# A transformer block with routed experts: the gate's inverse in its own buffer, and the first rows listed ahead of a norm

## The edit

The inverse of the gate rows is written to a buffer of its own, the scratch row `rows[:, b, 3, :]`, behind each batch's modulation, instead of in place in the first attention; the division reads it there. On VectorE, `records(0, 0)` comes ahead of `second_norm(0, 1)`. On TensorE, `ranks(0, 0)` comes ahead of the third of batch 1's key-value tiles instead of behind it.

```diff
+        inverse_gate = [rows[:, b, 3, :] for b in range(B)]
...
                 V.sem_inc(gb_ready, 1)
+                V.reciprocal(inverse_gate[b], gb[:, b, :])
...
                     tile_step(b, i)
-                    if b == 0 and i == 3:
-
-                        dve.wait_ge(gb_stored, 16)
-                        link(V.reciprocal(gate_rows, gate_rows))
                     if i == GT + 2:
                         divide(b, 0)
...
-                                gb[:, b, :].unsqueeze(1).unsqueeze(1).broadcast_to(shape), ALU.mult).then_inc(divided, 1)
+                                inverse_gate[b].unsqueeze(1).unsqueeze(1).broadcast_to(shape), ALU.mult).then_inc(divided, 1)
...
             attend(0)
             choose(0, 0)
+            records(0, 0)
             second_norm(0, 1)
-            records(0, 0)
             choose(0, 1)
...
             attend(0)
             turn_h2(0, 0)
             route(0, 0)
-            for i in range(GT - 1):
+            for i in range(GT - 2):
                 tile(1, i)
             ranks(0, 0)
+            tile(1, GT - 2)
             turn_h2(0, 1)
             route(0, 1)
             tile(1, GT - 1)
```

## What the kernel has to compute

```python
ga = (2 * (ga >= 0) - 1) * jnp.maximum(jnp.abs(ga), 0.25)
gb = (2 * (gb >= 0) - 1) * jnp.maximum(jnp.abs(gb), 0.25)
h = _layernorm(x) * (1 + ca) + sa
x = x + ga * attention(h, w_qkv, w_proj, b_proj)      # 8 heads, relu(q), relu(k)
h = _layernorm(x) * (1 + cb) + sb
# experts: sigmoid scores; the best 4 of 8 groups; the best 6 experts in them
# routed = sum over the 6 of score * down_e(silu(gate_e(h)) * up_e(h))
x = x + gb * (routed(h) + shared(h))
```

## Baseline

| What | Value |
|---|---|
| median of 3 runs | 521.53 us (520.57 to 522.17) |
| profiled execution | 520.88 us, span in the profile 519.1 us |
| TensorE matmul busy | 458.1 us (88%) |
| VectorE busy | 240.5 us (46%) |
| GpSimd busy | 288.2 us (56%) |
| chain that ended last | TensorE 82%, DMA 6%, VectorE 5%, issue 3% |
| TensorE busy and granted clock, 60 to 80 us | 16.26 of 20 us, 1.00 |
| the same, 80 to 100 us | 18.78 of 20 us, 0.76 |
| the same, 100 to 120 us | 16.95 of 20 us, 0.99 |
| the same, whole span | mean clock 0.945 |

### Profiler output for the unedited kernel

One profiled execution on the slowest core, in us unless ns is written; L12 is line 12 of the kernel. 1 busy time (PEld: TensorE's weight loads), 2 busy tenths in 40 slices (PEclk: granted clock), 3 DMA queues, 4 the chain that ended last, 5 costly groups with the idle time before them and its releaser, 6 DMA issues.

```text
span 519.1 us, 9613 instructions
## 1 busy us (share of the span) xinstructions
PE 458.1 (88%) x1994; PEld 317.8 (61%) x1995; DVE 240.5 (46%) x981; ACT 174.5 (34%) x429; POOL 288.2 (56%) x258
## 2 busy tenths in 40 slices
PE   5799889898799999999999999999999999998600
PEld 4354655546537456577777777777777777775400
DVE  1924687925888272133444444434444443433102
ACT  2222232221132221243444444434444444443200
POOL 1500811377777777755665656565566665565630
PEclk9999897899978999999999999999999999999755
DMA  7999511133348899956667666666776647565398
GB/s 276 343 333 370 212 42 41 49 117 133 130 159 240 286 294 332 350 161 109 101 113 119 104 101 116 116 102 96 123 118 103 112 90 110 89 104 77 39 260 245
DMA packets 86193, 83.25 MB, mean 160 GB/s; under 512 B 22329, under 2 KB 80155, under 8 KB 86172
## 3 DMA queue, kind: packets, MB, share of 16 engines
q1 hardware_dynamic: 63708, 50.49, 33.8%
q0 software_dynamic: 20160, 30.43, 30.9%
q10 hardware_dynamic: 2304, 2.10, 1.2%
HBM read 43.13 MB, written 40.90 MB: 162 GB/s over the span
## 4 chain that ended last, share of the span: by engine, by line
PE 82%; DMA 6%; DVE 5%; issue 3%; ACT 2%; POOL 1%; SPq 0%; DVEq 0%; POOLq 0%; ACTq 0%
PE bank L1491 24%; PE bank L1510 17%; PE bank L1405 8%; PE bank L1305 6%; PE bank L1484 5%; PE bank L1416 4%; PE bank L1501 4%; PE bank L1291 3%; DMA gate_up<-token_sums 3%; PE bank L1207 2%; PE bank L1378 2%; DMA token_sums<-tok_buf,dest 2%; DMA XH<-in_L_attn_x 1%; PE bank L1239 1%; PE bank L1343 1%
## 5 line engine op out<-in xcount | busy, mean ns | idle before, releaser
L609 POOL DMA_INDIRECT token_sums<-tok_buf,dest x104 | 161.4, 1552 | 104.9 <-ACT tok_buf L802 66.1
L1491 PE MATMUL bank<-gate_up,tok_buf 128*128 x416 | 141.7, 463 | 0.4 <-DVE tok_buf L1154 0.4
L579 POOL DMA_INDIRECT pair_rows<-XH,rows_i x96 | 95.4, 993 | 44.2 <-issue 28.7
L1510 PE MATMUL bank<-down,tok_buf 88*128 x416 | 109.0, 385 | 0.0
L1491 PEld LDWEIGHTS bank<-gate_up,tok_buf 128*128 128x128 f32 x416 | 78.8, 191 | 29.8 <-issue 2.3
L1154 DVE COPY tok_buf<-bank 128x256 f32<-128x256 f32 x104 | 44.1, 424 | 101.7 <-PE bank L1484 101.1
L802 ACT ACTIVATE tok_buf<-bank,tok_buf 128x256 f32<-128x256 f32 x104 | 49.2, 473 | 82.2 <-POOLq L608 58.9
L1510 PEld LDWEIGHTS bank<-down,tok_buf 88*128 88x128 f32 x416 | 70.7, 190 | 7.6 <-issue 0.2
L787 ACT ACTIVATE tok_buf<-bank 128x176 f32<-128x176 f32 x104 | 32.9, 316 | 50.2 <-PE bank L1491 49.5
L1484 PEld LDWEIGHTS bank<-ident,tok_buf 128*128 128x128 f32 x208 | 27.5, 142 | 34.6 <-issue 26.2
L793 ACT ACTIVATE tok_buf<-bank 88x256 f32<-88x256 f32 x104 | 39.4, 379 | 18.2 <-PE bank L1501 10.0
(11 more groups left out here) (165 smaller groups left out, 440.6 us busy)
## 6 DMA issues: line engine op xcount, KB each, us to landing
tok_buf<-pair_rows SPq DMA_DIRECT2D x104, 128.0 KB
gate_up<-in_L_ffn_gate_w SPq DMA_DIRECT2D x8, 704.0 KB, 8.4
gate_up<-in_L_ffn_up_w SPq DMA_DIRECT2D x8, 704.0 KB, 8.9
down<-in_L_ffn_down_w SPq DMA_DIRECT2D x2, 2816.0 KB
pair_rows<-sh_rows SPq DMA_DIRECT2D x1, 5120.0 KB, 19.2
XH<-in_L_attn_x SPq DMA_DIRECT2D x4, 512.0 KB, 9.8
gate_up<-token_sums SPq DMA_DIRECT2D x4, 512.0 KB, 5.5
gate_up<-token_sums POOLq DMA_DIRECT2D x4, 512.0 KB, 9.9
```

Source lines behind the costliest of these rows:

```text
L579: nc.gpsimd.indirect_dma_start(out=pair_rows, out_offset=bass.IndirectOffsetOnAxis(ap=rows_i[:, t, k:k + 1], axis=0), in_=XH[:, t, :], in_ ...
L609: nc.gpsimd.indirect_dma_start(out=token_sums[c % 2], out_offset=bass.IndirectOffsetOnAxis(ap=dest[:, c:c + 1], axis=0), in_=yw[:, c, :], ...
L1491: last = mm(banks[1 + c % 2][:, 0:M2], xT[:, c % 2, k, :], gate_up[:, bass.ds(e * (KC * M2) + k * M2, M2)], start=k == 0, stop=k == KC - 1)
L1510: last = mm(banks[4 + c % 2][:, 0:C], aT[0:KD, c % 2, m, :], down[0:KD, bass.ds(e * C + m * E * C, C)], start=m == 0, stop=m == 1)
```

## Measured

Run time went up by 1.3%.

| | Before | After |
|---|---|---|
| median of 6 runs | 521.60 us (520.57 to 522.75) | 528.61 us (526.60 to 530.93) |
| ratio | 1 | 1.0131, 95% interval 1.0099 to 1.0163 |
| span in the profile | 519.1 us | 525.7 us |
| mean granted clock | 0.945 | 0.938 |

The account below looks back on a forecast made before the run. TensorE, issuing in order, was taken to bound the stage, so VectorE's lateness in releasing it counts. Sum: 521.53 + 5.25 - 0.15 = 526.6 us; forecast 526.4 us, 8 times in 10 between 523.8 and 528.8, slower 0.88.

Parts of the forecast that it names:

- The delay of the norm: Ahead of tiles 4 to 7's norm, VectorE waits 1.63 us for ranks, spends 3.62 us on records: 5.25 us later.
- The delay passes through: On TensorE, one key-value tile is all there is for the gap, so the 5.25 us reach everything behind it.
- The reciprocal: Inverse moved behind the modulation: half falls into VectorE's idle time, half delays copies about 1.03 us; gain about 0.15 us.
- The clock: Behind TensorE's longer gap, the low-clock stretch may lengthen, costing up to 2 us more; not in the sum.
- GpSimd's earlier start: GpSimd dispatches some 1.7 us earlier, buying nothing: it must stop at batch 1's second deviation, which follows the later attention.
- The way to be not slower: Shorter attention keeps all 3.32 us and full clock behind the gap returns some 2 us: about 521.5 us.

## Review

### Why the prediction was right in its mechanism, and short by one term

**The main cause.** The kernel is 1.3% slower (521.60 to 528.61 us) because VectorE now works on the records of tiles 0 to 3 (the row numbers for their dispatch) before it normalises tiles 4 to 7, and TensorE, which bounds this stage and works through its list in order, can turn no tile that isn't normalised. With the order alone changed, and the inverse left where it was, the kernel ran at 1.0122 of the time before (95% interval 1.0081 to 1.0163); with VectorE's order alone put back, and all the rest of the change kept, at 0.9989 (0.9960 to 1.0017).

**The delay of the norm, predicted 5.25 us: right.** The prediction had VectorE wait 1.63 us for the ranks and work 3.62 us on the records; it waited 1.98 us and worked 3.53 us, and the norm started 5.49 us later, counted from the start of the choice. With half of the records put back behind the norm it started 3.42 us later than in the kernel before, and the kernel ran at 1.0054.

**The delay passes through: right.** The prediction said that one key-value tile is all that TensorE has for the gap. TensorE stood 3.80 us behind that tile, and it started to turn the tiles 5.16 us later, counted from the start of the first choice.

**The reciprocal, predicted 0.15 us of gain: not contradicted, and too small to be measured.** With the inverse moved alone the kernel ran at 0.9999 (0.9966 to 1.0031, which is 1.7 us to either side). The half of it that was made behind the second modulation took 1.75 us (estimated 1.66) and delayed the copies ahead of the first attention by 0.90 us (predicted 1.03). In one profile the attention gave 1.27 us back and in another 0.03, where TensorE's granted clock at its start was 0.64 against 0.76 before. In the kernel before, TensorE stood only 1.18 us for a reciprocal that held VectorE for 3.32 us; it had other work meanwhile.

**The clock: the term that was mis-sized.** The prediction allowed up to 2 us for slower matmuls behind the gap, but left them out of its sum and chose 526.4 us, 2.2 us below the 528.61 measured. The stretch from the norm's start to the next choice grew by 1.94 us (7.38 to 9.32), for the most part because the matmuls of the scores, those with the router, took 3.60 us and not 1.94. With it the sum is 528.5 us, by the terms as predicted. That this comes within 0.1 us of the measured time is partly luck: stretches that the change does not touch differ by 2 us from profile to profile. The range of 523.8 to 528.8 had room for the term, and the time lies 0.2 us inside its upper end.

The reason given for it, the longer gap, is at most a part: with four matmuls put into the gap whose result nothing reads, which left 0.38 us of it, the scores still took 3.58 us, and the kernel ran at 1.0110. With eight they took 1.94 us, but those ran 2.9 us past the gap. The traces show a matter of order in time. In the kernel before the clock fell at 97.0 us, right behind the scores; in the kernel after it fell inside the gap, over 4 us ahead of them, and with four matmuls in the gap just as they started. What sets the moment at which the clock falls stays open. The Trainium skill ("TensorE: Matmul & The Clock Gate", "Why this matters for your kernels") advises against idle gaps between bursts of matmuls; here taking the gap away was not enough. The same page ("What's actually happening") says that one kernel's count of slow matmuls varies from run to run with the phase of the clock gate. The traces agree: the four matmuls of the first queries, which are the same in all eight kernels and lie ahead of anything that the edits touch, took 5.10 to 6.75 us in the eight profiles.

**GpSimd's earlier start, predicted to buy nothing: right.** The dispatch of the first rows began 1.87 us earlier (1.7 predicted), and GpSimd then waited 11.15 us, against 1.68 before, for the statistics of the second batch, which came later with the attention.

**The way to be not slower** that the prediction named asked for the attention to keep all 3.32 us, and for some 2 us back from the clock. Neither came: the attention kept 1.27 us at most, ahead of which 0.90 us had been lost, and the clock took time.

### What to carry to other kernels

When two pieces of work on an engine are swapped, ask for each which engine waits for it, and whether that engine bounds the stage: here rows for a dispatch that had time to spare were listed ahead of a norm that the bounding engine needed next, and it cost 5.5 us at once. A step that waits for another engine's answer (here the ranks) belongs behind independent work, which covers the wait; put in front, it exposes the wait as well as itself (1.98 and 3.53 us here). An instruction that is long and lies in the chain of waits can still be worth almost nothing, if the bounding engine has other work of its own for that time: estimate its gain from the gap on that engine (1.18 us), not from its length (3.32 us). Here even that gain did not show in the time, as half of the reciprocal delayed other work where it was put.

### What the runs showed of the hardware

- A VectorE reciprocal of 128x256 took 1.75 us and of 128x512 3.32 us, where products and sums of 128x256 took 0.42 us.
- A matmul of 512 fp32 columns leaves two rows in the trace and takes 0.86 us at the full clock: with eight put in a row, at a granted clock of 1.00, the work behind them started 6.87 us after the first.
- The granted clock can fall to half without a long pause of TensorE. In the kernel before it fell at 97.0 us, and the longest idle time of TensorE in the 29 us ahead was 1.22 us. The same matmuls of the scores took 1.94, 2.68, 3.40 and 3.60 us in four of the kernels, by how much of them ran behind such a fall.
- Times of the loop and the tail, which no kernel of this study changed, ranged from 297.89 to 303.80 us over eight profiles, a spread of 5.9 us and nearly as much as the effect that was studied. The stretch from choice to choice, next to the change, was 21.28 and 21.27 us in the two kernels with the full new order, and 13.85 us in both with the old order on both engines.
